# Two mixture-of-experts layers: router softmax over the four chosen logits, other places for the router's pieces, a one-quad tile pipeline and token-major result rows

### Which function is being tuned?

```
x += 0.5 * ffn0(LN(x))     # 8 experts of width 128, gate by a zone of the sigmoid, all computed
x += attn0(LN(x))          # landmark attention
x += 0.5 * ffn0(LN(x))
x += 0.5 * ffn1(LN(x))     # 32 experts, 4 per token, and a shared expert of width 512
x += attn1(LN(x))          # windowed attention, 16 heads
x += 0.5 * ffn1(LN(x))

ffn1: logits = x @ router_w.T + router_bias
      scores = softmax(logits)                       # over 32
      topk_scores, topk_idx = top_k(scores, 4)
      topk_scores /= clip(sum(topk_scores), 1e-12)
      out = sum over the 4 chosen e of topk_scores[e] * down_e(silu(gate_e(x)) * up_e(x))
      out += sdown(silu(sgate(x)) * sup(x))
```

### What does the change do?

- The softmax over 32 becomes one over the four chosen: the four largest logits are taken first, and exp(l) of the differences to the first is formed from tanh(l / 2) as (1 + tanh) / (1 - tanh). The weights are formed in a new piece, "weights", and written into the rows to be scattered, which grow by four numbers (`ROW`, D + 8 to D + 12). `vector_weights` is gone.
- The pieces get new places, in a dict `SOON`, and for groups 1 and 2 in ffn0 `SPREAD`. The low part is a piece of its own, `vector_low`. The three parts of the tables are now handed over within steps (generators with a `yield` behind each). In attn1 all batches use `SOON`.
- In the second ffn0 GpSimd does the first 12 residual adds, and the first root stands behind the eighth of them; GpSimd's other order stays. On VectorE a step's pieces now stand ahead of its residual add, "variance" behind it; on ScalarE the copy, split and tanh now stand ahead of the scaling.
- A quad goes through in two rounds. In round n TensorE transposes quad n, transposes back quad n - 1, does the products of quad n and the down product of quad n - 1. ScalarE scales y by the row's own weight (`weighted_y`, four instructions) in place of VectorE's eviction.
- A token's four result rows lie together in `expert_rows`. The combine is one load a group, each with a buffer of its own, three adds on VectorE and one on GpSimd.
- The final store is one DMA a group.

The diff, cut (indentation is reduced by eight columns):

```diff
-ROW = D + 8
+ROW = D + 12
...
-    POOL.iota(rows_x[:, :, D + 4:ROW], pattern=[[P, NT], [T, 4]], base=0, channel_multiplier=1,
+    POOL.iota(rows_x[:, :, D + 4:D + 8], pattern=[[4 * P, NT], [1, 4]], base=0, channel_multiplier=4,
               allow_small_or_imprecise_dtypes=True).then_inc(*pool_const.inc)
...
-SLOT, GOAL = slice(D, D + TOPK), slice(D + TOPK, ROW)
+SLOT, GOAL_WEIGHT, WEIGHT = slice(D, D + TOPK), slice(D + TOPK, ROW), slice(D + 2 * TOPK, ROW)
...
+    VECTOR = ("variance", "normalised", "scores", "top", "hot", "counted", "weights", "rows")
+    TABLES = ("count", "tiles", "table")
+    SOON = dict(variance=0, normalised=1, transposes=1, copy=2, logits=2, split=3, scores=3, top=3, hot=4, counted=4,
+                exp=4, rank=4, weights=5, rows=5, low=6, count=6, tiles=7, table=8)
+    SPREAD = dict(SOON, top=4, hot=5, counted=5, weights=6, rank=6, rows=7, low=10)
...
     def scalar_exp(self, g):
-        zg = z[:, 4 * g:4 * g + 4, :]
         SCL.wait_ge(*route_exp_in(self.ins + g + 1))
-        SCL.activation(zg, zg, ACT.Exp).then_inc(*route_exp_done.inc)
+        SCL.activation(self.power[:, :, :], self.power[:, :, :], ACT.Tanh, scale=0.5).then_inc(*route_exp_done.inc)
...
-        spread = rg.unsqueeze(2).broadcast_to([P, 4, NE])
+        zg, power, whole = z[:, ids, :], self.power[:, :, :], self.whole[:, :, :]
         DVE.wait_ge(*logits_done(self.splits + g + 1))
         DV(DVE.tensor_tensor(zg, bank[7][:, 0:P].rearrange("p (t e) -> p t e", e=NE),
                              rbias[:, :].unsqueeze(1).broadcast_to([P, 4, NE]), ALU.add))
-        DV(DVE.tensor_reduce(out=rg, in_=zg, axis=AX, op=ALU.max))
-        DVE.tensor_tensor(zg, zg, spread, ALU.subtract).then_inc(*route_exp_in.inc)
-        DVE.wait_ge(*x_high_ready(self.splits + g + 1))
-        DVE.tensor_tensor(x_low[:, cols], xnT[:, cols], x_high[:, cols], ALU.subtract).then_inc(*sorted_low_ready.inc)
-        yield "scores"
-        DVE.wait_ge(*route_exp_done(self.outs + g + 1))
-        DV(DVE.tensor_reduce(out=rg, in_=zg, axis=AX, op=ALU.add))
-        DV(DVE.reciprocal(rg, rg))
-        DV(DVE.tensor_tensor(zg, zg, spread, ALU.mult))
         for t in ts:
             last = DVE.max(out=top[:, t, :], in_=z[:, t, :])
         DV(last)
+        DVE.tensor_tensor(power, top[:, ids, 0:TOPK], top[:, ids, 0:1].broadcast_to([P, 4, TOPK]), ALU.subtract).then_inc(*route_exp_in.inc)
+        yield "scores"
         for t in ts:
             last = DVE.max_index(out=topi[:, t, :], in_max=top[:, t, :], in_values=z[:, t, :])
         DV(last)
-        yield "top"
         expert_of = self.expert_of[:, g, :, :]
         DV(DVE.tensor_copy(expert_of, topi[:, ids, 0:TOPK].rearrange("p t n -> p n t")))
         DVE.tensor_scalar(rows_x[:, ids, SLOT].rearrange("p t n -> p n t"), expert_of, 1.0, None, ALU.add)
+        yield "top"
...
+        total = red["a"][:, ids]
+        DVE.wait_ge(*route_exp_done(self.outs + g + 1))
+        DV(DVE.tensor_scalar(whole, power, -1.0, 1.0, ALU.mult, ALU.add))
+        DV(DVE.reciprocal(whole, whole))
+        DV(DVE.scalar_tensor_tensor(out=power, in0=power, scalar=1.0, in1=whole, op0=ALU.add, op1=ALU.mult))
+        DV(DVE.tensor_reduce(out=total, in_=power, axis=AX, op=ALU.add))
+        DV(DVE.tensor_scalar(total, total, 1e-12, 2.0, ALU.max, ALU.mult))
+        DV(DVE.reciprocal(total, total))
+        DVE.tensor_tensor(rows_x[:, ids, WEIGHT], power, total.unsqueeze(2).broadcast_to([P, 4, TOPK]), ALU.mult)
+        yield "weights"
...
+        part = [own_sb(f"part{p}", [P, 4, 2]) for p in range(3)]
...
-        back = [own_sb("back", [P, TOPK, GW]), xnT[:, :].rearrange("p (n c) -> p n c", n=TOPK)]
+        back = [home.rearrange("p (t n d) -> p t n d", n=TOPK, d=D)
+                for home in (own_sb("back", [P, T])[:, :], xnT[:, :], x_high[:, :].bitcast(F32), x_low[:, :].bitcast(F32))]
+        pair = [home[:, :].rearrange("p (t d) -> p t d", d=D) for home in h + y[0:2]]
...
-                if g > 1:
-                    SP.wait_ge(*combined(g - 1))
-                for n in range(TOPK):
-                    SP.dma_start(back[g % 2][:, n, :].rearrange("p (t d) -> p t d", d=D),
-                                 expert_rows[n * T + g * GW:n * T + (g + 1) * GW, :].rearrange("(t p) d -> p t d", p=P)
-                                 ).then_inc(*back_loaded[g % 2].inc)
+                SP.dma_start(back[g].rearrange("p t n d -> p t (n d)"),
+                             expert_rows[g * TOPK * GW:(g + 1) * TOPK * GW, :].rearrange("(t p n) d -> p t (n d)", p=P, n=TOPK)
+                             ).then_inc(*back_loaded[g].inc)
...
+            for g in range(NG):
+                POOL.wait_ge(*back_loaded[g](1))
+                POOL.tensor_tensor(pair[g], back[g][:, :, 2, :], back[g][:, :, 3, :], ALU.add).then_inc(*pair_added.inc)
...
-            for n in range(QUADS + 2):
+            def weighted_y(q):
+                SCL.wait_ge(*goal_ready(q + 1))
+                SCL.wait_ge(*rows_mm(q + 1))
+                if q > 2:
+                    SCL.wait_ge(*returned[q % 3](4 * (q // 3)))
+                for i in range(4):
+                    cols = slice(i * P, (i + 1) * P)
+                    last = SCL.mul(y[q % 3][:, cols], bank[7][:, cols], part[q % 3][:, i, 1:2])
+                last.then_inc(*rows_out_ready.inc)
...
+            for n in range(QUADS + 1):
                 if n < QUADS:
                     high(n)
-                if 0 < n <= QUADS:
-                    silu(n - 1)
-                if n > 1:
-                    evict_hT(n - 2)
+                if n > 0:
+                    evict_hT(n - 1)
+                if n < QUADS:
+                    silu(n)
+                if n > 0:
+                    weighted_y(n - 1)
...
-                DV(DVE.tensor_tensor(match[:, :, :], match[:, :, :], rows[:, :, GOAL], ALU.mult))
-                DV(DVE.tensor_reduce(out=part[:, :], in_=match[:, :, :], axis=AX, op=ALU.add))
-                DVE.tensor_tensor(goal[:, js], part[:, :], self.spare_at[:, js], ALU.add).then_inc(*goal_ready.inc)
+                DV(DVE.tensor_tensor(both[:, :, :, :], rows[:, :, GOAL_WEIGHT].rearrange("p i (c n) -> p i c n", n=TOPK),
+                                     match[:, :, :].unsqueeze(2).broadcast_to([P, 4, 2, TOPK]), ALU.mult))
+                if q > 2:
+                    DVE.wait_ge(*rows_out_ready(q - 2))
+                DV(DVE.tensor_reduce(out=part[q % 3][:, :, :], in_=both[:, :, :, :], axis=AX, op=ALU.add))
+                DVE.tensor_tensor(goal[:, js], part[q % 3][:, :, 0], self.spare_at[:, js], ALU.add).then_inc(*goal_ready.inc)
...
-            def evict_y(q):
-                DVE.wait_ge(*rows_mm(q + 1))
-                if q > 2:
-                    DVE.wait_ge(*returned[q % 3](4 * (q // 3)))
-                DVE.tensor_copy(y[q % 3][:, :], bank[7][:, :]).then_inc(*rows_out_ready.inc)
...
-            for n in range(QUADS + 3):
-                if n < QUADS:
-                    low_t(n)
-                    goals(n)
-                if 0 < n <= QUADS:
-                    hidden(n - 1)
-                if n > 2:
-                    evict_y(n - 3)
+            for q in range(QUADS):
+                low_t(q)
+                goals(q)
+                hidden(q)
...
-                DVE.wait_ge(*back_loaded[g % 2](TOPK * (g // 2 + 1)))
-                for n in range(TOPK):
-                    for t in range(4):
-                        last = DVE.scalar_tensor_tensor(out=x[:, 4 * g + t, :], in0=back[g % 2][:, n, t * D:(t + 1) * D],
-                                                        scalar=wtab[:, 4 * g + t, n:n + 1], in1=x[:, 4 * g + t, :], op0=ALU.mult, op1=ALU.add)
-                    if n < TOPK - 1:
-                        DV(last)
-                last.then_inc(*combined.inc)
+                xg = x[:, 4 * g:4 * g + 4, :]
+                DVE.wait_ge(*back_loaded[g](1))
+                DV(DVE.tensor_tensor(xg, back[g][:, :, 0, :], xg, ALU.add))
+                DV(DVE.tensor_tensor(xg, back[g][:, :, 1, :], xg, ALU.add))
+                DVE.wait_ge(*pair_added(g + 1))
+                DVE.tensor_tensor(xg, pair[g], xg, ALU.add).then_inc(*combined.inc)
...
-            for n in range(QUADS + 3):
+            for n in range(QUADS + 1):
                 if n < QUADS:
                     transposes(n)
-                if 0 < n <= QUADS:
-                    gate_up_rows(n - 1)
-                if 1 < n <= QUADS + 1:
-                    transposes_h(n - 2)
-                if n > 2:
-                    down_rows(n - 3)
+                if n > 0:
+                    transposes_h(n - 1)
+                if n < QUADS:
+                    gate_up_rows(n)
+                if n > 0:
+                    down_rows(n - 1)
...
-    VECTOR = {0: ("variance",), 1: ("normalised",), 5: ("scores",), 7: ("top",), 8: ("hot",), 9: ("counted",), 11: ("rows",)}
-    TRANSPOSES, LOGITS, RANK = 2, 4, 9
-    COPY, SPLIT, EXP = 3, 4, 6
...
```

(48 more changed lines are left out.)

102 lines of the change are left out of this document (51 added, 51 removed).

### What does the profiler show before the change?

The page is one execution under the profiler, slowest core; times in us unless marked ns, Lnnn a source line. Parts: engine busy times, 40 slices in busy tenths (PEclk is TensorE's granted clock), DMA queues, the critical chain, the costliest instruction groups (busy, mean ns, idle before and its releaser), DMA issues.

```text
span 1032.2 us, 18553 instructions
## 1 busy us (share of the span) xinstructions
PE 756.1 (73%) x6284; PEld 634.7 (61%) x6284; DVE 603.9 (59%) x1829; ACT 391.4 (38%) x922; POOL 422.5 (41%) x436
## 2 busy tenths in 40 slices
PE   4799888999999979777967777403877874977600
PEld 4688555589777668666856776302666764867500
DVE  4755685678577666676545544228577652744307
ACT  2577445655254347556313333101533311433200
POOL 4200140035460230063771777731116772777750
PEclk9899979999899879889887999755976986999855
DMA  9999940000320310010114443143001113444235
GB/s 263 283 283 280 274 133 2 1 4 5 103 62 1 104 40 1 1 44 25 52 52 101 117 119 96 54 125 92 1 6 41 54 56 84 126 107 111 61 99 143
DMA packets 138379, 93.01 MB, mean 90 GB/s; under 512 B 10832, under 2 KB 133200, under 8 KB 138288
## 3 DMA queue, kind: packets, MB, share of 16 engines
q1 hardware_dynamic: 126096, 69.75, 26.9%
q0 software_dynamic: 10176, 21.39, 6.2%
q10 hardware_dynamic: 2016, 0.69, 0.3%
HBM read 33.72 MB, written 58.06 MB: 89 GB/s over the span
## 4 chain that ended last, share of the span: by engine, by line
PE 42%; POOL 22%; DVE 15%; issue 11%; DMA 4%; ACT 3%; SPq 1%; ACTq 1%; DVEq 0%; POOLq 0%
POOL expert_rows L712 14%; POOL sorted_rows L470 7%; PE banks L1107 5%; PE banks L1618 4%; DVE x L785 3%; PE banks L1647 3%; PE banks L421 3%; PE banks L1665 3%; PE banks L423 3%; PE banks L422 2%; DMA back<-expert_rows 1%; PE banks L1579 1%; PE banks L1544 1%; PE banks L1656 1%; PE banks L164 1%
## 5 line engine op out<-in xcount | busy, mean ns | idle before, releaser
L712 POOL DMA_INDIRECT expert_rows<-y,goal x190 | 182.0, 958 | 96.9 <-issue 54.6
L470 POOL DMA_INDIRECT sorted_rows<-rows_x,row_of x128 | 124.0, 969 | 71.9 <-issue 37.1
L991 ACT ACTIVATE ys<-banks,wtab 128x128 f32<-128x128 f32 x256 | 73.2, 369 | 70.7 <-PE banks L1107 55.6
L837 PE MATMUL banks<-routed_down,hT 128*128 x384 | 57.5, 296 | 54.2 <-DVE y L770 51.8
L770 DVE COPY y<-banks 128x512 f32<-128x512 f32 x48 | 33.2, 691 | 98.8 <-DMA expert_rows<-y,goal 98.7
L1107 PE MATMUL banks<-w,hT 128*128 128x128 f32 x512 | 74.1, 291 | 22.2 <-DVE hT L1035 22.2
L1107 PEld LDWEIGHTS banks<-w,hT 128*128 128x128 f32 x512 | 70.3, 204 | 31.1 <-DVE hT L1035 27.6
L421 PE MATMUL banks<-x_high,w_high 128*128 128x512 f32 x192 | 88.1, 459 | 0.0
L837 PEld LDWEIGHTS banks<-routed_down,hT 128*128 128x128 f32 x384 | 49.8, 203 | 61.5 <-issue 61.4
L203 POOL TENSOR_TENSOR rstd<-rstd,mhalf 128x4 f32<-128x4 f32 x16 | 16.5, 1034 | 163.1 <-DVE rstd L180 163.1
L423 PE MATMUL banks<-x_high,w_low 128*128 128x512 f32 x192 | 79.0, 411 | 0.0
(11 more groups left out here) (298 smaller groups left out, 1907.8 us busy)
## 6 DMA issues: line engine op xcount, KB each, us to landing
sorted_rows<-zeros SPq DMA_DIRECT2D x32, 1088.0 KB, 12.4
tile<-sorted_rows SPq DMA_DIRECT2D x192, 68.0 KB
routed_low<-in_ffn_w SPq DMA_DIRECT2D x8, 512.0 KB, 3.9
back<-expert_rows SPq DMA_DIRECT2D x16, 256.0 KB, 3.5
xnT<-expert_rows SPq DMA_DIRECT2D x16, 256.0 KB, 4.8
w<-in_ffn_w SPq DMA_DIRECT2D x20, 192.0 KB, 4.3
expert_rows<-y,goal POOLq DMA_INDIRECT x190
routed_down<-in_ffn_w SPq DMA_DIRECT2D x8, 256.0 KB, 5.2
```

What stands on the lines that cost most here:

```text
L470: POOL.indirect_dma_start(sorted_rows, bass.IndirectOffsetOnAxis(self.row_of[:, g, 4 * part + t:4 * part + t + 1], 0), rows_x[:, 4 * g + t ...
L712: POOL.indirect_dma_start(expert_rows, bass.IndirectOffsetOnAxis(goal[:, 4 * q + i:4 * q + i + 1], 0), y[q % 3][:, i * P:(i + 1) * P], Non ...
L837: last = PE.matmul(bank[7][:, i * P:(i + 1) * P], hT[q % 2][:, i * P:(i + 1) * P], routed.down[:, w, :].rearrange("p o c -> p (o c)"), sta ...
L991: last = SCL.mul(ys[s % 2][:, j * P:(j + 1) * P], bank[4 + s % 2][:, j * P:(j + 1) * P], wtab[:, t, e:e + 1])
```

### What were the times without the change?

| | |
|---|---|
| median of 3 runs | 1035.74 us (1030.09 to 1036.75) |
| profiled execution, its own time | 1033.74 us |
| its span | 1032.2 us |
| busy in the span: TensorE | 756.1 us, 73% |
| VectorE | 603.9 us, 59% |
| GpSimd | 422.5 us, 41% |
| ScalarE | 391.4 us, 38% |
| mean granted TensorE clock | 0.861 |

### What did the forecast say?

Five stages (dispatches, tile stages, combines) were taken to set the time, GpSimd's scatters leading the chain. 1033.7 - 16.5 + 2 x 1.0 - 2 x 8.8 - 2.6 (final store) + 9 = 1008 us, range 995 to 1031.

### What happened to the run time?

Run time went down by 1.5%.

The changed kernel takes 1018.4 us (median of 10 runs, 1015.3 to 1021.0) against 1034.6 for the kernel before: ratio 0.985, interval 0.983 to 0.987. The forecast was 1008 with a range of 995 to 1031. The direction was right and the time lies in the range, but of the 26 us only 16 came by the medians. The profiled execution, for which the sum was made, took 1020.3 us, its span is 1019.0; against the span before (1032.2) 13.2 us are gone.

What follows compares the result with a forecast made beforehand.

Steps and rivals of the forecast that it cites:

- Second dispatch: Attention: added VectorE work and closer places delay group 2's root, and the last scatter with it: +9 us, bounds +3 and +14.
- Rival 4: Attention's rounds absorb the added pieces in their idle time: 999 to 1002 us; chance 0.12.
- First dispatch: Second ffn0, 64 scatters: group 3's root comes 13.5 us earlier and waits shrink by 3.0, so 16.5 us are saved.
- Rival 3: Second ffn0: group 3's root doesn't come sooner, steps staying VectorE-bound with mask waits: 1022 us; chance 0.13.
- rival 5: ScalarE's table loads stay, since tanh isn't in silu's set: 1014 us; chance 0.07.
- Tile stages: Two stages of 95 GpSimd scatters each: scatters stay, the shorter pipeline's first turn costs +1.0 us a stage, bounds -1.4 and +4.
- The ring: Tile stages: products, down product, scaling, cast and low part take 4.96 us a quad, inside GpSimd's 5.05.
- a tile stage beyond 125 us: Sign given in advance: a tile stage longer than this makes the forecast wrong.
- Rival 1: Tile stages: TensorE at its lower clock feeds GpSimd too slowly: 1111 us, or 1060 if half the quads; chance 0.08.
- Rival 2: Tile stages, mild slow feeding of GpSimd: 0.3 to 0.5 us a quad over, 1022 to 1031 us; chance 0.12.
- Combines: After each tile stage: transfer now binds, 17.8 us after the last landing against 26.6, saving 8.8 us, twice; bounds 6 and 11.
- Nothing: Items put at no effect: longer sorted_rows rows (3% on hidden clearing) and four removed weight instructions behind the tables.

Runs made afterwards that it cites:

- e11: The changed kernel, but in the attention the hand-overs lie a round further apart, with the same VectorE work ahead of each root: 1009.7 us, ratio 0.978.
- e2: The changed kernel with GpSimd's attention queue reordered, part 0 of each group ahead of the next group's root and parts 1 to 3 behind it: 1001.9 us, ratio 0.969.
- e1: The changed kernel, but in the attention the pieces stand at the places of the kernel before: 999.9 us, ratio 0.968.
- e7: The changed kernel, but the combine's four additions a group are all on VectorE, none on GpSimd: 1019.3 us, ratio 0.986.
- e8: The changed kernel, but tile stages go three quads deep again, with the scaling kept on ScalarE and five weight buffers: 1018.1 us, ratio 0.985.
- e5: The changed kernel, but ScalarE takes exp in place of tanh, so table loads return; weights are wrong, for timing alone: 1023.8 us, ratio 0.992.

### Why was the prediction right or wrong?

**Second dispatch (+9, measured +18.6): the term that was mis-sized.** Of its parts, the work ahead of root 2 was 5.5 less 0.5 and measured 4.4. The waits were put at "about 2 us an interval more, two intervals: 4"; they measure 13.1. The mechanism was the one named, and the place too, but I priced each hand-over far too low. There are three of them an interval (transposes, logits, rank), which I had named, and each holds its own product as well: the trace before has 1.12 us for the transposes and 1.05 and 1.10 for the logits, the changed kernel has 1.92 for the logits, at a lower clock. The 13.1 hold what that lower clock adds; e11 shows 8.4 of them to be waits that other places take away. From root 2 to the last scatter it takes 78.5 us instead of 77.4, since some scatters last 1.1 to 1.4. The upper bound of +14 ("lower clock throughout") was the nearest thing to what came, and it was too low as well. The range held the time because other cases reached further, not because this term's bounds were good. Rival 4 (the rounds absorb the pieces) is refuted by the result itself: root 2 came 17.4 us later.

**"Early row numbers are no use to a queue that is full": wrong as a reading of the changed kernel.** GpSimd's queue was full from root 2 on before. In the changed kernel it stands empty for 24.2 and 20.2 us ahead of roots 1 and 2, with group 0's numbers ready at 745.5. What is late is the root, and the scatters behind it; e2 shows that the order alone was worth 16.5 us. The forecast treated an order as given and did not ask what the earlier numbers would be worth in another one.

**First dispatch (-16.5, measured -13.1 here).** The forecast had the root of group 3 come 13.5 us sooner and 3.0 us of waits gone; the root came 10.9 sooner, and 2.1 went behind it. The other profiles in which the second ffn0 and GpSimd's order there are those of the changed kernel (e1, e2, e7, e8, e11) have the last scatter at 524.2, 525.0, 528.5, 528.7 and 526.5; with the profile above the mean is 526.8, 14.0 sooner than 540.8, where 524 was forecast. The steps of a cycle took 24.1 us (424.52 to 448.61) against 22.9 worked out and 30.9 before; the first cycle lost 2.2 us (24.7 to 26.9) for the 1.5 put in. The transposes wait 2.1 to 3.6 us for the normalised rows, for the 1 us in the sum: the same underpricing as in the attention, where it cost more. The 1 us at step 3 was made up again: the hidden product of step 4 comes 0.8 us later (389.46 instead of 388.62), that of step 8 at 397.64 instead of 397.74. Rival 3 fell, since the root of group 3 did come sooner, and rival 5 too: silu's table served the tanh, and e5 prices the loads at 5.4 us, where the rival had 6.

**Tile stages (+1.0 each, measured +1.3 and +1.0).** The right sum from two parts that were both off. The ring, from one quad of the changed kernel:

```profile
580.83 1.05 PE L856 MATMUL banks<-routed_down,hT 128*128 x8
...
581.98 1.14 ACT L759 ACTIVATE y<-banks,part 128x128 f32<-128x128 f32 x4 [0.34 <-PE banks L856]
...
582.99 0.60 ACT L736 CAST t_high<-banks 128x512 fp32r<-128x512 f32 x1
583.63 0.69 DVE L777 TENSOR_TENSOR t_low<-banks,t_high 128x512 fp32r<-128x512 f32 x1 [1.27 <-ACT t_high L736]
584.46 0.38 PE L837 MATMUL banks<-routed_high,t_high 128*128 x1 [1.39 <-DVE t_low L777]
...
585.97 0.27 PE L856 MATMUL banks<-routed_down,hT 128*128 x1
```

The starts are 1.15, 1.01, 0.64, 0.83 and 1.51 apart: 5.14 us, not 4.96: the down product with its hand-over is 0.06 longer than in the sum, the low part with its own 0.09, the cast 0.03. So the ring, not GpSimd, sets the pitch, by 0.09 a quad: 2.1 us a stage (120.8 from first to last scatter against 118.7), of which the earlier first scatter gives back 0.8 and 1.1. The decision between ring and scatters had 2% to spare in the forecast, and missed by 2%. The sign "a tile stage beyond 125 us" must be read from first to last scatter, 120.8 here; from the first transposes it was 131.9 before as well. Rival 1 had TensorE at its lower clock after each pause. The pause is there, 1.39 us in every ring, and the granted clock over the 120.8 us is 0.99, so nearly all at the upper level, above the 0.89 of the same stretch before. The Trainium skill (TensorE: Matmul & The Clock Gate, HAM oscillation) has a loop that starts cold after every wait; this one did not, and the 1111 us did not come. The prediction stretched that rule: the page's loop waits for a DMA in every turn, and longer than the 1.39 us here. Rival 2 put 0.3 to 0.5 over; it was 0.09.

**Combines (-8.8 each, measured -8.7 and -9.4).** The loads came in at some 380 GB/s (381 from 675 to 684 us, 380 from 1002 to 1012) instead of the 300 of the sum, so the last one landed 13.8 us behind the last scatter's landing instead of 15.6. Behind it the additions took 4.1 us instead of 2.2, since VectorE's additions take 1.63 to 1.75 us instead of 0.69 where GpSimd's run beside them, and GpSimd's own 1.26 to 1.77; in e7, without GpSimd's, all of VectorE's take 0.69. The Trainium skill (GPSIMD Engine Reference, Key points) says that GpSimd shares its SBUF interfaces with VectorE, with contention where VectorE reads two SBUF inputs, and the trace agrees. It was right to weigh this and wrong to keep it out of the sum; the two misses hid each other, so the fit of the combines is in part luck.

**Nothing.** The clearing of `sorted_rows` cost nothing that can be seen (root 0 of the second ffn0 comes at 402.36 us instead of 401.78), but its 3% was wrong by far (below).

### What carries over to other kernels?

Where an engine's queue is written out by hand, look for its idle time ahead of an item that is not ready while ready items stand behind it; when a change makes some inputs earlier, reorder the queue with it, or the gain stays in the gap. Moving a producer and its consumer into the same round of a software pipeline costs a hand-over in every in-order queue that both pass: count them one by one, each with the product that it holds, at the clock of that stretch. A ring within 2% of another engine's pitch should be forecast as a tie, with the excess bounded from both sides.

### What did the runs show of the hardware?

With rows of 560 bytes instead of 544 the clearing DMAs take 19.2 us instead of 12.4, for 3% more bytes (DMA issues: KB each, us to landing), before and then after:

```profile
sorted_rows<-zeros SPq DMA_DIRECT2D x32, 1088.0 KB, 12.4
```
```profile
sorted_rows<-zeros SPq DMA_DIRECT2D x32, 1120.0 KB, 19.2
```

From 50 to 100 us the rate is 197 GB/s where it was 282, both with the DMA engines full. It is hidden here, for the rows are needed 200 us later; which property of the row makes it slow was not tried. Result rows of 2 KB, in loads of 1 MB, come in at some 380 GB/s, where rows of 512 bytes, in loads of 256 KB, had 291; which of the two did it was not tried apart.
